# Second LayerNorm: normalised rows written in place by ScalarE, which also empties values and logits, with two biases applied later

**Profiler page.** One profiled execution on the slowest core, in us unless ns is written; L12 is line 12 of the kernel. 1 busy time (PEld: TensorE's weight loads), 2 busy tenths in 40 slices (PEclk: granted clock), 3 DMA queues, 4 the chain that ended last, 5 costly groups with the idle time before them and its releaser, 6 DMA issues. The chain is left out here.

```text
span 2129.4 us, 32992 instructions
## 1 busy us (share of the span) xinstructions
PE 1814.8 (85%) x10302; PEld 920.4 (43%) x10302; DVE 1440.5 (68%) x4017; ACT 931.2 (44%) x1188; POOL 575.5 (27%) x453
## 2 busy tenths in 40 slices
PE   4999998888865783488999999899999998899997
PEld 3444555455554441122322222223222225677776
DVE  7458885599894896488888888788888852212111
ACT  4014432634320343145766676567666673131221
POOL 4000000399885456600101010111011012222221
PEclk7899999899987996578999999899999999999999
DMA  4200000000001447420303030212112006232320
GB/s 149 100 0 0 0 0 0 1 1 0 1 1 56 138 134 161 111 51 1 67 5 55 18 61 12 39 35 45 28 33 39 1 2 223 84 127 82 122 75 14
DMA packets 67036, 110.37 MB, mean 52 GB/s; under 512 B 15384, under 2 KB 50462, under 8 KB 64080
## 3 DMA queue, kind: packets, MB, share of 16 engines
q1 hardware_dynamic: 61520, 97.35, 17.1%
q0 software_dynamic: 5376, 11.27, 1.6%
HBM read 71.71 MB, written 40.18 MB: 53 GB/s over the span
## 5 line engine op out<-in xcount | busy, mean ns | idle before, releaser
L1890 DVE TENSOR_REDUCE at_peak<-at_pM 128x1 f32<-128x512 f32 (+3 forms) x1152 | 705.2, 657 | 151.4 <-PE at_pM L1757 86.0
L1849 ACT ACTIVATE at_prob<-at_pS 128x1024 f32<-128x1024 f32 (+3 forms) x640 | 541.9, 895 | 291.9 <-PE at_pS L1790 290.1
L1790 PE MATMUL at_pS<-op_q,op_k 128*128 128x512 bf16 (+7 forms) x1280 | 322.5, 369 | 4.3 <-ACT at_prob L1849 1.8
L1805 PE MATMUL at_pO<-at_prob,op_v 128*17 128x512 f32 (+3 forms) x2560 | 299.6, 540 | 24.3 <-POOL at_prob L1716 23.7
L1757 PE MATMUL at_pM<-op_k,op_q 64*128 64x512 bf16 (+3 forms) x1280 | 236.2, 374 | 81.8 <-DVE at_peak L1890 49.5
L1716 POOL TENSOR_SCALAR_AFFINE_SELECT at_prob<-at_prob 128x512 f32<-128x512 f32 x128 | 81.5, 637 | 779.7 <-ACT at_prob L1849 779.5
L1757 PEld LDWEIGHTS at_pM<-op_k,op_q 64*128 64x128 bf16 x1280 | 65.1, 94 | 407.9 <-DVE at_peak L1890 341.5
L1790 PEld LDWEIGHTS at_pS<-op_q,op_k 97*128 97x128 bf16 (+1 forms) x1280 | 95.4, 100 | 143.0 <-ACT at_prob L1849 58.0
L2098 PE MATMUL me_pH<-me_xT,ex_w 128*128 128x320 f32 x512 | 141.3, 437 | 0.6 <-DVE me_xT L2147 0.6
L2108 PE MATMUL me_pO<-ex_w,me_h 128*128 128x256 f32 x640 | 139.7, 379 | 0.6 <-ACT me_h L2129 0.6
L2108 PEld LDWEIGHTS me_pO<-ex_w,me_h 128*128 128x128 f32 x640 | 120.9, 190 | 17.3 <-ACT me_h L2129 1.1
(11 more groups left out here) (234 smaller groups left out, 2556.3 us busy)
## 6 DMA issues: line engine op xcount, KB each, us to landing
ex_w<-in_w SPq DMA_DIRECT2D x16, 1024.0 KB, 8.2
split_rows<-pj_parts SPq DMA_DIRECT2D x32, 384.0 KB, 3.3
op_q<-split_rows SPq DMA_DIRECT2D x96, 128.0 KB, 3.7
op_k<-split_rows SPq DMA_DIRECT2D x96, 128.0 KB, 4.1
moe_in<-ss_empty SPq DMA_DIRECT2D x20, 258.0 KB, 4.3
ex_xe<-moe_in SPq DMA_DIRECT2D x8, 645.0 KB, 4.4
v_padded<-pj_vp SPq DMA_DIRECT2D x32, 136.0 KB, 3.0
op_v<-v_padded SPq DMA_DIRECT2D x8, 544.0 KB, 3.7
```

Source lines behind the costliest of these rows:

```text
L1790: last = nc.tensor.matmul(pS[:, pair, odd, r * P:], k[0:ROWS_OF[odd], s, odd, pair, kt * P:(kt + 1) * P], q[0:ROWS_OF[odd], s, odd, pair, ...
L1805: last = nc.tensor.matmul(pO[32 * h:32 * h + VCOLS, r * P:], v[:, s, kt, h * VCOLS:(h + 1) * VCOLS], prob[:, step % RING, h, r * P:], star ...
L1849: nc.scalar.activation(prob[:, step % RING, pair * 2:pair * 2 + 2, r * P:], pS[:, pair, :, r * P:], ACT.Exp, scale=HD ** -0.5).then_inc(p_ ...
L1890: nc.vector.tensor_reduce(peak[:, pairs[0]:pairs[-1] + 1, odd, qs, ch], pM[:, bank, 0:len(pairs) * width].rearrange("p (r k) -> p r k", r= ...
```

**Timings so far.**

| what | before |
|---|---|
| device time, median of 3 runs | 2130.75 us |
| the profiled execution: its own time | 2131.2 us |
| the profiled execution: its span | 2129.4 us |
| PE busy in the span | 1814.8 us (85%) |
| VectorE busy | 1440.5 us (68%) |
| ScalarE busy | 931.2 us (44%) |
| GpSimd busy | 575.5 us (27%) |
| projection stage, first transposes to the end of the last bf16 part | 683.6 to 823.0 us |
| VectorE busy in 743 to 759 us of it | 15.34 of 16.00 us |
| PE, ScalarE, GpSimd busy there | 11.52, 6.31, 8.76 us |

**Computes.**

```python
xn = (x - mean) / sqrt(var + 1e-5)
# attention, 16 heads of 16
Q = xn @ Wq + bq; K = xn @ Wk + bk; V = xn @ Wv + bv
Q, K = rope_pair(Q, K)
attn = softmax(mask(Q K^T) / 4)
att = (attn @ V) @ Wo + bo
# experts, T = 4096 rows
logits = xn @ gate_w.T + gate_b
idx = argmax(softmax(logits)); top_prob = max(softmax(logits))
# each expert takes the first 640 of its rows of xn
out = x + att + expert_output(xn, idx, top_prob)
```

**Modification.** ScalarE normalises as `res * rstd + shift`, with shift = -mean * rstd from VectorE, straight into `rows`, the tile that is later scattered to the experts; the transposes read from there, and the tile `xn` and the copy `keep` are gone. ScalarE also copies values and logits out of `pV`, without their biases. The value bias goes through Wo into the output bias (`bo + bv @ Wo`, one small product in `route`), and the gate bias is added to all logits at once in `route`. PE's loop over pairs of blocks is unrolled.

```diff
@@ ScalarE in norm_project
-                def keep(n):
-                    act.wait_ge(xn_ok, n * SUB + SUB)
-                    act.nop().then_inc(relay, 1)
-                    nc.scalar.activation(rows[:, bass.ds(n * SUB, SUB), 0:D], xn[:], ACT.Copy).then_inc(kept, 1)
+                def normalise(n):
+                    act.wait_ge(var_ok, n * 3 + 3)
+                    for s in range(SUB):
+                        tile = bass.ds(n * SUB + s, 1)
+                        nc.scalar.activation(rows[:, tile, 0:D].rearrange("p a n -> p (a n)"), res[:, tile, :].rearrange("p a n -> p (a n)"),
+                                             ACT.Identity, scale=rstd[:, s:s + 1], bias=shift[:, s:s + 1]).then_inc(xn_ok, 1)
...
+                def heads(j, h, qk):
+                    for s in range(qk * 2, qk * 2 + 2):
+                        act.wait_ge(v_ok, j * SUB + s + 2)
+                        act.nop().then_inc(relay, 1)
+                        nc.scalar.activation(vp[:, h, :, s, :, 0:HD], pV[:, s % 2, 0:D].rearrange("p (g h c) -> p g h c", g=HG, c=HD),
+                                             ACT.Copy)
+                        lg = logits[:, bass.ds(j * SUB + s, 1), :].rearrange("p a e -> p (a e)")
+                        nc.scalar.activation(lg, pV[:, s % 2, D:D + EXPERTS], ACT.Copy).then_inc(v_left, 1)
...
                         if more:
-                            keep(j + 1)
+                            normalise(j + 1)
                             turn(j + 1, 1 - h)
                         act.wait_ge(store_free, j + 1)
                         first_part(j, h, 0)
+                        heads(j, h, 0)
                         second_part(j, h, 0)
                         if not final:
                             root(j + 2)
                         first_part(j, h, 1)
+                        heads(j, h, 1)
                         second_part(j, h, 1)
@@ TensorE in norm_project
-                            last = nc.tensor.transpose(pT[:, d, s * P:(s + 1) * P], xn[:, s, d * P:(d + 1) * P], ident[:])
+                            last = nc.tensor.transpose(pT[:, d, s * P:(s + 1) * P], rows[:, n * SUB + s, d * P:(d + 1) * P], ident[:])
...
-                with pe.Fori(0, BLOCKS // 2 - 1) as jj:
-                    two_blocks(jj, False)
-                two_blocks(BLOCKS // 2 - 1, True)
+                for jj in range(BLOCKS // 2):
+                    two_blocks(jj, jj == BLOCKS // 2 - 1)
@@ VectorE in norm_project
-                def normalise(n):
+                def scales(n):
                     dve.wait_ge(std_ok, n + 1)
+                    if not isinstance(n, int) or n > 0:
+                        dve.wait_ge(xn_ok, n * SUB)
                     nc.vector.reciprocal(rstd[:], std[:]).then_inc(var_ok, 1)
-                    dve.wait_ge(var_ok, n * 2 + 2)
-                    dve.wait_ge(turned, n + 1)
-                    dve.wait_ge(kept, n + 1)
-                    for s in range(SUB):
-                        row = res[:, bass.ds(n * SUB + s, 1), :].rearrange("p a n -> p (a n)")
-                        nc.vector.tensor_scalar(xn[:, s, :], row, mv[:, s, 0:1], rstd[:, s:s + 1],
-                                                ALU.subtract, ALU.mult).then_inc(xn_ok, 1)
+                    dve.wait_ge(var_ok, n * 3 + 2)
+                    nc.vector.scalar_tensor_tensor(shift[:], mv[:, :, 0], -1.0, rstd[:], ALU.mult, ALU.mult).then_inc(var_ok, 1)
...
                         if not (final and h):
-                            normalise(j + 1)
+                            scales(j + 1)
                         for qk in range(2):
                             rotate(j, qk)
-                            dve.wait_ge(store_free, j + 1)
-                            for s in range(qk * 2, qk * 2 + 2):
-                                dve.wait_ge(v_ok, j * SUB + s + 2)
-                                nc.vector.tensor_tensor(vp[:, h, :, s, :, 0:HD], pV[:, s % 2, 0:D].rearrange("p (g h c) -> p g h c", g=HG, c=HD),
-                                                        bv[:].rearrange("p (g h c) -> p g h c", g=HG, c=HD), ALU.add).then_inc(v_left, 1)
-                                lg = logits[:, bass.ds(j * SUB + s, 1), :].rearrange("p a e -> p (a e)")
-                                nc.vector.tensor_tensor(lg, pV[:, s % 2, D:D + EXPERTS], gate_b[:], ALU.add).then_inc(v_left, 1)
                             if qk == 0 and not final:
                                 variance(j + 2)
@@ route
             def _(pe):
-                pe.wait_ge(w_ok, 64)
-                pe.wait_ge(step, 7)
+                pe.wait_ge(operands.w_ok, 64)
+                pe.wait_ge(bv_ok, 1)
+                for d in range(DC):
+                    last = nc.tensor.matmul(pb[:, 0:D], operands.bvs[:, d, :], wo[:, d, :], start=d == 0, stop=d == DC - 1)
+                last.then_inc(bias_made, 1)
+                pe.wait_ge(w_ok, 80)
+                pe.wait_ge(step, 8)
...
-                dve.wait_ge(w_ok, 64)
+                dve.wait_ge(w_ok, 80)
+                then(nc.vector.tensor_tensor(logits[:], logits[:], places.gate_b[:].unsqueeze(1).broadcast_to((P, TILES, EXPERTS)), ALU.add))
```

More of the change, by code:

```diff
@@ L1052, in sb @@
             return c.enter_context(nc.sbuf_tensor("pj_" + name, shape, dt))
-        xn = sb("xn", [P, SUB, D])
         stats = sb("stats", [P, SUB, 6])
@@ L1057, in norm_project @@
         rstd = sb("rstd", [P, SUB])
+        shift = sb("shift", [P, SUB])
         xT = sb("xT", [P, 2, DC, BLK])
@@ L1061, in norm_project @@
         b = [sb("b" + n, [P, 2]) for n in "qk"]
-        bv = sb("bv", [P, D])
-        gate_b = sb("gate_b", [P, EXPERTS])
         cos = sb("cos", [P, BATCH, SEQ])
@@ L1073, in norm_project @@
         pV = c.enter_context(nc.psum_tensor("pj_pV", [P, 2, BLK], F32))
-        (w_ok, stat, var_ok, std_ok, xn_ok, turned, kept, x_ok, p_ok, p_left, v_ok, v_left, rot, r_ok, part0, part1,
+        (w_ok, stat, var_ok, std_ok, xn_ok, turned, x_ok, p_ok, p_left, v_ok, v_left, rot, r_ok, part0, part1,
          part2, rest1, padded, store_free, relay) = (sem("pj_" + n) for n in (
-             "w_ok", "stat", "var_ok", "std_ok", "xn_ok", "turned", "kept", "x_ok", "p_ok", "p_left", "v_ok", "v_left",
+             "w_ok", "stat", "var_ok", "std_ok", "xn_ok", "turned", "x_ok", "p_ok", "p_left", "v_ok", "v_left",
              "rot", "r_ok", "part0", "part1", "part2", "rest1", "padded", "store_free", "relay"))
@@ L1083, in norm_project @@
         loads = [(w[0][:], inp["Wq"]), (w[1][:], inp["Wk"]), (wv[:, :, 0:D], inp["Wv"]), (wv[:, :, D:], inp["gate"]),
-                 (b[0][:], inp["bq"]), (b[1][:], inp["bk"]), (bv[:], inp["bv"].broadcast_to((P, D))),
-                 (gate_b[:], inp["gate_b"].broadcast_to((P, EXPERTS)))]
+                 (b[0][:], inp["bq"]), (b[1][:], inp["bk"])]
         assert BATCH == 2 and BLOCKS == 8
@@ L1117, in _ @@
                                                  parts[:, h, qk, :, half, :]).then_inc(stored[h], 16)
-                            sp.wait_ge(v_left, j * SUB * 2 + SUB * 2 + 3)
+                            sp.wait_ge(v_left, j * SUB + SUB + 2)
                             for g in range(HG):
@@ L1147, in _ @@
                 act.nop().then_inc(v_ok, 1)
+                act.nop().then_inc(v_left, 2)
                 def root(n):
-                    act.wait_ge(var_ok, n * 2 + 1)
+                    act.wait_ge(var_ok, n * 3 + 1)
                     nc.scalar.activation(std[:], std[:], ACT.Sqrt).then_inc(std_ok, 1)
-                def keep(n):
-                    act.wait_ge(xn_ok, n * SUB + SUB)
-                    act.nop().then_inc(relay, 1)
-                    nc.scalar.activation(rows[:, bass.ds(n * SUB, SUB), 0:D], xn[:], ACT.Copy).then_inc(kept, 1)
+                def normalise(n):
[4 more added lines that the diff above has]
+                                             ACT.Identity, scale=rstd[:, s:s + 1], bias=shift[:, s:s + 1]).then_inc(xn_ok, 1)
                 def turn(n, h):
-                    act.wait_ge(turned, n + 2)
+                    act.wait_ge(turned, n + 1)
                     if not isinstance(n, int) or n > 1:
@@ L1185, in two_blocks @@
                         first_part(j, h, 1)
+                        heads(j, h, 1)
                         second_part(j, h, 1)
+                act.wait_ge(padded, 2)
                 root(0)
-                keep(0)
+                normalise(0)
                 turn(0, 0)
@@ L1221, in two_blocks @@
                             for s in range(qk * 2, qk * 2 + 2):
-                                pe.wait_ge(v_left, (j * SUB + s) * 2 + 1)
+                                pe.wait_ge(v_left, j * SUB + s + 1)
                                 for d in range(DC):
@@ L1229, in _ @@
                 pe.wait_ge(w_ok, W_ALL)
-                with pe.Fori(0, BLOCKS // 2 - 1) as jj:
-                    two_blocks(jj, False)
-                two_blocks(BLOCKS // 2 - 1, True)
```

(31 more changed lines are left out.)

**After the run.** Slower: a run takes 0.72% more time than it did.

| what | before | after |
|---|---|---|
| device time, median | 2129.55 us (4 runs, 2127.2 to 2131.59) | 2144.55 us (4 runs, 2140.7 to 2149.32) |
| ratio to before, 95% interval | | 1.0072 [1.0048, 1.0096] |
| the profiled execution: own time, span | 2131.2, 2129.4 us | 2140.7, 2139.0 us |
| VectorE busy, ScalarE busy | 1440.5, 931.2 us | 1406.9, 950.2 us |
| start of transposes to the next, mean of five blocks | 16.2 us | 18.8 us |

The account below looks back on a forecast made before the run. VectorE set the projection stage's pace; afterwards a chain through ScalarE would: 8.6 + 1.7 + 8.0 = 18.3 us per block, up to 18.7, against 16.2. Five periods add 10.5 to 12.5 us, giving 2142.5 us, range 2136 to 2150.

Parts of the forecast that it names:

- VectorE's relief does not shorten the period, because ScalarE's order replaces it: Projection stage: VectorE loses about 5 us per block, but transposes wait longer because ScalarE normalises behind the second bf16 part.
- The chain to the second part is 8.6 us: Projection block, start of keys' rotation to end of second bf16 part: 9.0 us read, 8.6 us estimated without GpSimd-VectorE disturbance.
- Values and logits fit into ScalarE's wait for GpSimd: Projection block: ScalarE's emptying of values and logits fits into its wait for GpSimd's subtraction.
- Four normalising activations add 1.7 us: ScalarE, per block: four activations of 256 columns at 0.42 us, about 1.7 us, measured by the exponential of 256 columns.
- From the transposes to the next keys' rotation PE takes 8.0 us, as in the block read before: PE, per block: 7.8 us from start of transposes to the next keys' rotation, and 0.2 us more.
- A period of 18.3 to 18.7 us, 10.5 to 12.5 us over five blocks: Third to eighth block: period 18.3 us, up to 18.7, against 16.2; five periods stretch by 2.1 to 2.5 us each.
- The first two blocks and the last come out even: Ends of the projection stage: about even, with two weight loads fewer, then values that wait for ScalarE.
- The router's additions hide behind the loading of the attention's operands: Router: its additions should hide, since attention begins only when its operands land, after PE's 23.39 us of idleness.
- If nothing held the normalisation back, about 2115 us: Projection stage: bf16 parts not delaying normalisation, period loses 3.1 us of PE idleness, about 2115 us; chance of faster 0.06.
- the forecast chain: Per block: keys' rotation, first bf16 part, values and logits, GpSimd's subtraction, second part, normalisation, then transposes; period 18.3 us.

**Why the prediction was right.**

**The main cause** of the 15.0 us is the place of the normalisation in ScalarE's program. ScalarE normalises block j+2 only after it has written the second bf16 part of block j's keys, for which it waits for GpSimd, and PE's transposes wait for the normalised rows. The chain from the keys' rotation to the transposes grew from about 8.4 to 10.5 us: 2.1 us of the 2.6 us by which each block grew, from 16.2 to 18.8 us. With the normalisation moved ahead of the second part, and nothing else changed, the kernel took 2120.54 us: 24 us less than the changed kernel and 9.6 us less than the kernel before.

- *VectorE's relief does not shorten the period, because ScalarE's order replaces it.* Right. VectorE lost 33.6 us of work, 4.2 us per block and not the 5 us of the prediction, and then waited 6.79 us for PE in the block read.
- *The chain to the second part is 8.6 us.* It measured 764.11 + 1.06 - 756.68 = 8.5 us.
- *Values and logits fit into ScalarE's wait for GpSimd.* Right: with them back on VectorE the kernel took 2148.36 us, not less than the changed kernel's 2144.55 us, and the second part started 3.29 us behind the first, as in the changed kernel.
- *Four normalising activations add 1.7 us.* The first mis-sized term: they took 2.06 us. The measure was the router's exponential of 256 columns, 0.42 us, which is given neither a scale nor a bias; these read both per row and took 0.586 us each and overlapped, so that four took 2.06 us. The Trainium skill (ScalarE: Activation LUTs, section "What ACT_TABLE_LOAD costs") gives 186 ns + 0.833 ns per column, about 93 ns more for each scale or bias that is a column in memory, and an overlap of about 93 ns. An estimate from that page is 186 + 213 + 186 = 585 ns, and the trace agrees: 586 ns.
- *From the transposes to the next keys' rotation PE takes 8.0 us, as in the block read before.* The second mis-sized term: the mean of five blocks was 18.8 - 10.5 = 8.3 us, and before it had been 7.8 us, not 8.0. The prediction carried one block's length over and did not ask what a longer wait does to PE's clock. (The values in its rows are those of the block before the transposed one; the length is the same.) Behind the wait of 5.33 us the granted clock was 0.69 to 0.81, at its upper level (2.4 GHz) for only a part of the stretch, and the stretch to the end of the keys' projection took 7.5 to 8.8 us; at 1.00 it takes 6.1 us. With PE given useless matmuls in the wait the clock was 1.00 in five of six stretches and the kernel took 2134.81 us, 9.7 us less. That is the price of the low clock in the changed kernel, and not its share of the loss, for most of it was there before: one block of the kernel before had 6.2 us at 1.00, four had 7.4 to 7.9 us at 0.78 to 0.82, in the mean 7.4 us against 8.1 us after. This term makes 0.5 us of the 2.6 us by which a block grew. The Trainium skill (TensorE: Matmul & The Clock Gate, section "What's actually happening") says that the clock has two levels, 1.2 and 2.4 GHz, set by how busy PE has been; the trace agrees, with eight transposes at 1.97 us behind the long wait and 1.09 us behind 1.06 us of idleness.
- *A period of 18.3 to 18.7 us, 10.5 to 12.5 us over five blocks.* It was 18.8 us and 13.0 us, just above both, by the two terms.
- *The first two blocks and the last come out even.* The first did in sum, and in part by luck: from the start of the stage to the third block's transposes it took 33.3 us, and 33.1 us before. Up to the second block's transposes 2.1 us were gained, with PE's wait of 3.77 us for the gate bias's transfer gone, as the prediction had it. The next 2.3 us were lost not to values that wait for ScalarE but to the same long chain: PE waited 7.04 us for the normalised rows of the third block, and 4.67 us before. The last did not: from its transposes to the router 840.66 - 804.79 = 35.9 us, against 34.2 us before, with its values' matmuls 0.41 us late behind ScalarE's logits and the stretch behind its transposes at 8.6 us instead of 7.8 us.
- *The router's additions hide behind the loading of the attention's operands.* Right: the attention began 26.5 us after the router's first instruction, and 28.6 us before. Why the operands landed earlier was not tested.
- *If nothing held the normalisation back, about 2115 us.* Moving it ahead of the second part gave 2120.54 us, with 2.70 us of PE's wait left. The normalisation still stands behind the rotation, the first part and the values.

The time of 2144.55 us lies inside the range of 2136 to 2150 us and 2 us above the forecast. Part of that nearness is luck. The forecast change was about 11.5 us from 2131 us, and the measured one is 15.0 us, from a kernel before that took 2129.55 us beside it. The stage shows the forecast chain with two terms that were a little short, 12.7 us in all; the other 2.3 us of the 15.0 us were not located.

**What to carry to other kernels.**

Work moved to an idle engine takes a place in that engine's order: before moving it, list what stands ahead of it there and what those instructions wait for. Here the idle engine's waits for GpSimd were the place for the new work, and standing behind such a wait made a gain of 10 us a loss of 15 us. A wait of PE is to be priced with the clock behind it, read from stretches of the same work at either clock. A change with several parts is worth timing by halves: without the moved normalisation it gained 7 us.

**What the hardware showed that was not expected.**

Adding work to PE made the kernel faster: 10 more matmul instructions in each of six blocks, 4.46 us of PE's time each, brought 2144.55 us down to 2134.81 us, because in five of the six blocks eight transposes then took 1.09 us and not 1.97 us and the two tiles of values 1.95 us and not 2.5 to 3.7 us. A wait's length did not fix the clock behind it: with the normalisation moved forward, the same wait of 2.7 us was followed by a granted clock of 1.00 four times and of 0.78 once.

Four normalisations on VectorE took 1.38 us when GpSimd was idle and 3.19 us when GpSimd's subtraction of 2.29 us ran beside them; the same on ScalarE took 2.06 to 2.08 us in every block. So in the steady state ScalarE was the faster engine for it. The Trainium skill (SBUF — State Buffer, section "SBUF: two separate sides") says that GpSimd and VectorE, in VectorE's modes with two ports, share a pair of ports that one instruction holds to its end, while ScalarE waits for neither. The trace agrees: beside GpSimd one of VectorE's four instructions took 2.21 us and the others 0.40 to 0.41 us.
